# A graph layer on eight cores: the last 32 of 7168 rows move to 128 partitions as quarters, and ACT shares the final scaling

## The chip, the cores and the metric

One Trainium2 chip; the kernel runs as one program on all 8 of its cores, each with its own part of the result and no exchange between them. The time is the device time of the slowest core in microseconds (us). Engines: PE multiplies matrices (PEld loads its weights), DVE and ACT work on vectors, POOL is the general one, SP issues transfers (DMA).

## The reference

```python
def gnn(x, adj, W, b):                    # x is h below
    adj_hat = adj + eye(8192)
    d = 1.0 / sqrt(adj_hat.sum(axis=1))
    norm_adj = d[:, None] * adj_hat * d[None, :]
    return (norm_adj @ x) @ W.T + b

h = maximum(layernorm(x), 0.0)            # x: 8192 x 256, adj: 8192 x 8192, W: 256 x 256, f32
out = x + gnn(h, adj, W, b)
```

## The kernel before

Each core makes 1024 rows of the result (its own rows, `OT` = 8 tiles of 128). It needs d of all 8192 rows: d of its own rows it sums from its columns of the transposed matrix (`lane_sums`, POOL), for the other 7168 rows it reads the rows themselves, 56 tiles (`FT`) of 128 rows, each in chunks of 2048 columns (1 MB), six chunk buffers in a ring. A chunk of even number is summed by DVE (line 413), one of odd number by ACT (line 348), into `parts`; DVE adds the parts (line 458), POOL raises the total to the power -0.5 (line 336), DVE improves it by a Newton step (lines 419, 421) and makes the tile's scale. A buffer is loaded again by SP (line 239) as soon as its sum is done. So nearly 278 MB pass through each core.

The matrix product of tiles 0 to 51 goes through `m_ps`: ACT scales the tile's h by d (`dh`, line 380) and PE multiplies it with the tile's columns (line 475). The last four tiles (`LATE` = 52) take another way, so that little is left to do behind their sums: at tiles 50 and 51 PE turns their h (line 504) and multiplies it with W (line 513), ACT scales that by rstd (`g_late`, line 386); behind each tile's total DVE makes `dg` = g_late times d (line 429), and PE multiplies the tile's columns with it into `out_ps` (line 534, 8 matmuls for the 8 own tiles, 128 deep). `weighted(f)` (line 521) multiplies the collected m with W; PE does half 0 ahead of tile 52, half 1 between tiles 54 and 55.

The four chunks of tile 55 come as 2048, 2048, 1024, 1024 and 1024, 640, 384 columns (`LAST_PIECES`). Behind its eight matmuls, one by one, DVE multiplies by the own rows' d and adds x and bias (line 465), and SP stores in five parts, the last two of 128 KB (line 254).

The order on each engine is as written; engines wait for each other by semaphores only.

Of the kernel before, what the change touches and what calls it, by code (L numbers as in the profile page):

```python
# [13 lines left out]
P = 128  # L14
N = 8192
F = 256
FH = F // P
# [11 lines left out]
CHUNK = 2048  # L29
LAST_PIECES = [(CHUNK // 2, CHUNK // 2), (CHUNK // 2, CHUNK * 5 // 16, CHUNK * 3 // 16)]  # L30
WIDTHS = [[CHUNK] * (N // CHUNK)] * (FT - 1) + [[CHUNK] * (N // CHUNK - 2) + [w for s in LAST_PIECES for w in s]]
CHUNKS = [(tile, sum(w[:i]), width) for tile, w in enumerate(WIDTHS) for i, width in enumerate(w)]
FIRST_CHUNK = [sum(map(len, WIDTHS[:tile])) for tile in range(FT + 1)]
CHUNK_SLOTS = 6
PIECES_AT = FIRST_CHUNK[FT] - sum(map(len, LAST_PIECES))
# [26 lines left out]
LATE = FT - 4  # L62
T_DONE = 2 * max(q for q in range(PAIRS) if T_LOADS[q]) + 1
# [3 lines left out]
STORES = [(0, 2), (2, 4), (4, 6), (6, 7), (7, 8)]  # L67
# [12 lines left out]
def gnn_kernel(nc, x_rows, adj_rows, adj_cols, w_t, bias, out_rows):  # L80
# [3 lines left out]
    with ExitStack() as ctx:  # L84
# [8 lines left out]
        t_own = sb("t_own", [P, OT, OWN])  # L93
        x_ring = [sb(f"x_ring{s}", [P, GROUP, F]) for s in range(X_SLOTS)]
# [9 lines left out]
        ones = sb("ones", [P, 1])  # L104
        minus_half = sb("minus_half", [P, OT])
# [5 lines left out]
        parts = sb("parts", [P, FT, PARTS])  # L111
        total = sb("total", [P, FT])
        root = sb("root", [P, FT])
        newton_row = sb("newton_row", [P, FT])
# [3 lines left out]
        own_scale = sb("own_scale", [P, OT])  # L118

        h_turned = sb("h_turned", [P, FT - LATE, F])  # L120
        g_late = sb("g_late", [P, FT - LATE, F])
# [10 lines left out]
        own_sums_ps = banks[:, 7, 0:OT]  # L132
        bias_ps = banks[:, 4, 0:F]
        turned_ps = banks[:, 4:6, :]
        g_ps = banks[:, 6:8, :]
        out_ps = banks[:, :, 0:F]

# [32 lines left out]
        g_ready = sem("g_ready")  # L170
        m_by_act = sem("m_by_act")
# [3 lines left out]
        out_done = sem("out_done")  # L175
# [16 lines left out]
        def chunk_of(n):  # L192

            at, first = PIECE_PLACES[n - PIECES_AT] if n >= PIECES_AT else (n, 0)
            return chunk[at % CHUNK_SLOTS][:, first:first + CHUNKS[n][2]]

        def landed(n):

            if n >= PIECES_AT:
                return piece_in[n - PIECES_AT], 16  # L200
            return chunk_in[n % CHUNK_SLOTS], 16 * (n // CHUNK_SLOTS + 1)

# [3 lines left out]
        def _(sp):  # L206
# [12 lines left out]
            def load_t(pair):  # L219
# [14 lines left out]
            for n, (tile, first, width) in enumerate(CHUNKS):  # L234
                if n >= CHUNK_SLOTS:
# [3 lines left out]
                sp.dma_start(chunk_of(n), adj_rows[tile, :, first:first + width]  # L239
                             ).then_inc(landed(n)[0], 16)  # L240

                if n != FIRST_CHUNK[tile] + 3:
                    continue
# [8 lines left out]
            for first, behind in STORES:  # L252
                sp.wait_ge(result_ready, behind)
                sp.dma_start(out_rows[:, first:behind, :], x_own[:, first:behind, :]).then_inc(out_stored, 16)
# [3 lines left out]
        def _(pool):  # L258
# [21 lines left out]
            pool.memset(ones[:, :], 1.0)  # L280
            pool.memset(ones_row[0:1, :], 1.0)
            pool.memset(parts[:, 0:FT - 1, len(WIDTHS[0])], 1.0)
            pool.memset(parts[:, FT - 1, len(WIDTHS[-1]):len(WIDTHS[-1]) + 1], 1.0)
# [16 lines left out]
            def add_tiles(pair):  # L300
# [11 lines left out]
                pool.tensor_tensor(lane_sums[:, :], lane_sums[:, :], t_of(2 * pair + 1), ALU.add).then_inc(t_added, 1)  # L312
                pool.wait_ge(t_added, T_ORDER.index(pair) + 1)

            for pair in NORMS[-1]:
                normalise(pair)
            for tile in range(FT):
# [11 lines left out]
                if tile == OWN_SUMS_AT + 1:  # L329
# [3 lines left out]
                                       ALU.mult).then_inc(own_scale_ready, 1)  # L333

                pool.wait_ge(total_ready, tile + 1)
                pool.tensor_tensor(root[:, tile:tile + 1], total[:, tile:tile + 1], minus_half[:, 0:1],  # L336
                                   ALU.pow).then_inc(root_ready, 1)

        @block.scalar
        def _(act):  # L340
            def sum_chunks(tile, which):
                for i in which:
                    n = FIRST_CHUNK[tile] + i
                    if n % 2 == 0:
# [4 lines left out]
                                         accum_out=parts[:, tile, i:i + 1]).then_inc(act_summed, 1)  # L349
# [3 lines left out]
            for tile in range(FT):  # L353
                chunks = list(range(len(WIDTHS[tile])))
                sum_chunks(tile, chunks[:2])
                if tile == OWN_SUMS_AT + 2:
                    act.wait_ge(own_scale_ready, 1)
                    act.wait_ge(h_ready, NORM_ORDER.index(TILES // 2 - 1) + 1)
                    for k in range(OT):
                        nc.scalar.activation(h_own[:, k, :], h_own[:, k, :], ACT.Copy,  # L360
                                             scale=own_scale[:, k:k + 1]).then_inc(own_dh_ready, 1)
                if tile == TURN_AT + 1:
                    act.wait_ge(turned, 1)
                    for k in range(2):
                        last = nc.scalar.copy(h_turned[:, 2 * k:2 * k + 2, :],
                                              turned_ps[:, k, :].rearrange("p (a f) -> p a f", a=2))
# [15 lines left out]
                if tile == TURN_AT + 1:  # L382
                    act.wait_ge(g_made, 1)
                    for late in range(FT - LATE):
                        g = g_ps[:, late // 2, F * (late % 2):F * (late % 2) + F]
                        last = nc.scalar.activation(g_late[:, late, :], g, ACT.Copy,
                                                    scale=rstd[:, LATE + late:LATE + late + 1])
                    last.then_inc(g_ready, 1)

        @block.vector  # L390
        def _(dve):
# [15 lines left out]
            def sum_chunks(tile, which):  # L407
                for i in which:
# [4 lines left out]
                    nc.vector.tensor_reduce(parts[:, tile, i:i + 1], chunk_of(n), AX, ALU.add).then_inc(dve_summed, 1)  # L413
# [161 lines left out]
```

## Time and profile before

| | us |
|---|---|
| median of 3 runs (840.92 to 843.0) | 842.18 |
| the profiled execution | 843.42 |
| its span, core 7 (the cores: 838.7 to 841.3) | 841.3 |
| PE busy | 357.2 (42%) |
| DVE busy | 336.7 (40%) |
| POOL busy | 320.8 (38%) |
| ACT busy | 258.7 (31%) |
| transfers of SP's queue, share of 16 engines' span | 98.2% |

Times within the execution count from the span's start. A row of a timeline gives start, length, engine, line and operation, output and inputs with shapes, the count, and in brackets how long the engine stood idle before and what ended it; "128*128" is the weight's shape. An f32 matmul of the program is two matmul rows in the trace, each with a load of its weights, so 8 matmuls are x16. PEclk is the clock that PE was granted, 1.00 being 2.4 GHz and 0.50 being 1.2 GHz.

### The profile page before, as it was taken

To read this page: it belongs to the slowest core of one execution; us is meant where nothing else is said; L and a number is where in the kernel's file an instruction comes from. 1 tells how busy PE (TensorE), PEld (TensorE's weight loads), DVE (VectorE), ACT (ScalarE), POOL (GpSimd) and SP (SyncE) were. 2 spreads that over 40 slices of the span, in tenths; PEclk is the share of its full clock that TensorE was granted. 3 is DMA by queue.
4 is the path that set the end of the run, shared out by engine and by line. 5 is a ranking of instruction groups with operands and counts; after the bars stand their busy time and mean duration, and the time that the engine had idled before them with its cause. 6 is when DMAs were issued, how large, how long until landed. Compare 5 with 4: busy or idle time off the path is not lost.

```text
span 841.3 us, 2989 instructions; the slowest of 8 cores (838.7 to 841.3 us)
## 1 busy us (share of the span) xinstructions
PE 357.2 (42%) x618; PEld 155.8 (19%) x618; DVE 336.7 (40%) x477; ACT 258.7 (31%) x296; POOL 320.8 (38%) x403
## 2 busy tenths in 40 slices
PE   0253253333324322524334343435343345798646
PEld 0121021111111100101111111112111112333435
DVE  3334234234244333444334433334443344443545
ACT  1323223322332232233223333323332234433432
POOL 5544554542634375475642244134223422220000
PEclk9966756666766867757866786666667666799967
DMA  8999999999999999999999999999999999999994
GB/s 258 342 339 333 339 336 339 337 334 338 344 331 340 333 336 341 326 344 337 339 328 342 340 340 338 333 333 337 337 337 337 342 335 335 333 337 340 336 339 168
DMA packets 39332, 278.34 MB, mean 331 GB/s; under 512 B 4369, under 2 KB 4754, under 8 KB 5778
## 3 DMA queue, kind: packets, MB, share of 16 engines
q1 hardware_dynamic: 39314, 278.15, 98.2%
q14 instruction: 13, 0.11, 0.0%
q8 instruction: 5, 0.08, 0.0%
HBM read 277.09 MB, written 1.05 MB: 331 GB/s over the span
## 4 chain that ended last, share of the span: by engine, by line
DMA 85%; ACT 5%; issue 5%; POOL 2%; DVE 2%; PE 1%; SPq 0%; POOLq 0%; DVEq 0%
DMA chunk<-adj_rows 85%; ACT chunk L348 5%; DVE parts L413 1%; POOL lane_sums L312 1%; POOL lane_sums L311 1%; PE banks L534 1%; SPq L239 0%; POOL h_own L296 0%; POOL root L336 0%; DVE newton_row L419 0%; POOL rstd L270 0%; DVE stats L400 0%; POOLq L84 0%; DVE scale L434 0%; DVE newton_row L421 0%
## 5 line engine op out<-in xcount | busy, mean ns | idle before, releaser
L475 PE MATMUL banks<-t_tiles,dh 128*128 128x512 f32 x416 | 293.1, 870 | 453.3 <-ACT dh L380 453.3
L413 DVE TENSOR_REDUCE parts<-chunk 128x1 f32<-128x2048 f32 (+1 forms) x114 | 256.4, 2249 | 257.5 <-DMA chunk<-adj_rows 257.3
L348 ACT ACTIVATE chunk<-chunk 128x2048 f32<-128x2048 f32 (+1 forms) x113 | 213.7, 1891 | 440.2 <-DMA chunk<-adj_rows 440.2
L475 PEld LDWEIGHTS banks<-t_tiles,dh 128*128 128x128 f32 x416 | 114.4, 289 | 630.6 <-issue 620.6
L336 POOL TENSOR_TENSOR root<-total,minus_half 128x1 f32<-128x1 f32 x56 | 31.0, 554 | 327.3 <-DVE total L458 327.0
L458 DVE TENSOR_REDUCE total<-parts 128x1 f32<-128x5 f32 (+1 forms) x56 | 8.9, 158 | 157.6 <-ACT chunk L348 157.5
L311 POOL TENSOR_TENSOR lane_sums<-lane_sums,t_tiles 128x1024 f32<-128x1024 f32 x28 | 65.6, 2342 | 4.5 <-DMA t_tiles<-adj_cols 4.0
L312 POOL TENSOR_TENSOR lane_sums<-lane_sums,t_tiles 128x1024 f32<-128x1024 f32 x28 | 65.6, 2344 | 2.2
L296 POOL TENSOR_SCALAR x_ring<-x_ring,meanvar 128x256 f32<-128x256 f32 x56 | 63.7, 1146 | 2.9
L291 POOL TENSOR_SCALAR var_eps<-meanvar 128x2 f32<-128x2 f32 x32 | 7.3, 228 | 149.8 <-DVE meanvar L404 149.6
L380 ACT ACTIVATE dh<-x_ring,scale 128x256 f32<-128x256 f32 x52 | 26.4, 508 | 121.9 <-DVE scale L434 121.9
L419 DVE TENSOR_SCALAR newton_row<-root,total 128x1 f32<-128x1 f32 x56 | 15.3, 273 | 68.4 <-POOL root L336 68.4
L534 PE MATMUL banks<-dg,t_tiles 128*128 128x256 f32 x64 | 21.4, 508 | 16.5 <-DVE dg L429 16.5
L475 PE MATMUL banks<-t_own,h_own 128*128 128x512 f32 x64 | 28.1, 592 | 0.0
L400 DVE BATCH_NORM_STATS2 stats<-x_ring 128x6 f32<-128x256 f32 x56 | 20.8, 413 | 8.0 <-DMA x_ring<-x_rows 8.0
L270 POOL TENSOR_TENSOR rstd<-var_eps,minus_half 128x2 f32<-128x2 f32 x32 | 22.9, 715 | 2.7
L348 ACT ACTIVATION_READ_ACCUMULATOR chunk<-chunk 128x1 f32 x113 | 21.1, 186 | 0.0
L534 PEld LDWEIGHTS banks<-dg,t_tiles 128*128 128x128 f32 x64 | 16.4, 262 | 21.5 <-issue 18.2
L475 PEld LDWEIGHTS banks<-t_own,h_own 128*128 128x128 f32 x64 | 12.2, 190 | 15.3 <-issue 15.3
L434 DVE TENSOR_SCALAR scale<-root,newton_row,rstd 128x1 f32<-128x1 f32 x52 | 14.2, 273 | 1.9
L311 POOL TENSOR_TENSOR lane_sums<-lane_sums,t_own 128x1024 f32<-128x1024 f32 x4 | 9.4, 2352 | 0.3
L312 POOL TENSOR_TENSOR lane_sums<-lane_sums,t_own 128x1024 f32<-128x1024 f32 x4 | 9.4, 2349 | 0.3
(47 smaller groups left out, 110.8 us busy)
## 6 DMA issues: line engine op xcount, KB each, us to landing
chunk<-adj_rows SPq DMA_DIRECT2D x222, 1024.0 KB, 19.6
t_tiles<-adj_cols SPq DMA_DIRECT2D x28, 1024.0 KB, 20.0
x_ring<-x_rows SPq DMA_DIRECT2D x7, 1024.0 KB, 22.7
t_own<-adj_cols SPq DMA_DIRECT2D x4, 1024.0 KB, 22.1
chunk<-adj_rows SPq DMA_DIRECT2D x3, 512.0 KB, 15.5
x_own<-x_rows SPq DMA_DIRECT2D x1, 1024.0 KB, 25.5
out_rows<-x_own SPq DMA_DIRECT2D x3, 256.0 KB, 2.3
chunk<-adj_rows SPq DMA_DIRECT2D x1, 320.0 KB, 16.0
```

Source lines behind the costliest of these rows:

```text
L270: step(pool.tensor_tensor(out, v, minus_half[:, 0:n], ALU.pow))
L296: last = pool.tensor_scalar(h_of(tile), x[:, i + k, :], meanvar[:, tile, 0:1], 0.0, ALU.subtract, ALU.max)
L311: step(pool.tensor_tensor(lane_sums[:, :], lane_sums[:, :], t_of(2 * pair), ALU.add))
L312: pool.tensor_tensor(lane_sums[:, :], lane_sums[:, :], t_of(2 * pair + 1), ALU.add).then_inc(t_added, 1)
L336: pool.tensor_tensor(root[:, tile:tile + 1], total[:, tile:tile + 1], minus_half[:, 0:1], ALU.pow).then_inc(root_ready, 1)
L348: nc.scalar.activation(rows, rows, ACT.Copy, accum_out=parts[:, tile, i:i + 1]).then_inc(act_summed, 1)
L380: nc.scalar.activation(dh[:, tile % DH_SLOTS, :], h_of(tile), ACT.Copy, scale=scale[:, tile:tile + 1]).then_inc(dh_ready, 1)
L400: last = nc.vector.bn_stats(stats[:, 2 * pair + k, :], x[:, i + k, :])
L413: nc.vector.tensor_reduce(parts[:, tile, i:i + 1], chunk_of(n), AX, ALU.add).then_inc(dve_summed, 1)
L419: nc.vector.tensor_scalar(n, y, y, s, ALU.mult, ALU.mult).then_inc(newton_step, 1)
L475: last = nc.tensor.matmul(m_ps[:, IH * f + k, :], features[:, P * f:P * f + P], t_of(tile)[:, BANK * k:BANK * k + BANK], start=start, stop ...
L534: last = nc.tensor.matmul(out_ps[:, k, :], t_of(tile)[:, P * k:P * k + P], dg[:, tile % 2, :], start=False, stop=tile == FT - 1, skip_grou ...
```

## The change

The 56th row tile is cut in two: its first 96 rows stay a tile (now 96 deep) and come earlier; its last 32 rows follow as a 57th tile in which each row lies as four quarters of 2048 columns on four partitions, so 32 rows fill 128 partitions and one chunk buffer; it comes in pieces of 1024, 640 and 384 columns. The host lays out `rest_rows` and, for the matmuls, `rest_cols` (32 rows times 4 groups of 128 own rows, two halves) in that way. What follows from it:

- The four part sums of a row stand on four partitions. PE adds them with a matrix `comb` (ones where two partitions differ by a multiple of 32), and by that gives the total to all four. These one-column matmuls (`rest_total`) stand between the fourth and fifth matmul of the 96 rows.
- The 32 rows meet their columns in eight matmuls 32 deep, each on one quarter of the array's rows, four to a half.
- h of the last four tiles is scaled by rstd ahead of the turn (ACT, tile 50), h of the 32 rows is copied four times, g has a fifth tile.
- `weighted(1)` stands behind tile 53, not 54.
- For own tiles 2, 3, 6 and 7 (`BY_ACT`) PE adds (x + bias) / d to the sum as an identity matmul (`based`), so ACT only multiplies by d at the end; DVE keeps tiles 0, 1, 4, 5. Both wait for a whole half of the last matmuls. There are four stores of 256 KB, the last issued by ACT.
- Own row sums get eight more one-column matmuls for the 32 rows' columns; the last load of `t_tiles` is three transfers; POOL makes `comb` at the start.

```diff
+QUARTERS = 4
+REST = P // QUARTERS
+LAST_ROWS = P - REST
+ROWS_OF = [P] * (FT - 1) + [LAST_ROWS, P]
+REST_PIECES = [(CHUNK // 2, CHUNK * 5 // 16, CHUNK * 3 // 16)]
...
-STORES = [(0, 2), (2, 4), (4, 6), (6, 7), (7, 8)]
+BY_ACT = [2, 3, 6, 7]
+STORES = [(0, 2), (2, 4), (4, 6), (6, 8)]
...
+                if pair == PAIRS - 1:
+                    sp.dma_start(t_tiles[pair % T_SLOTS][:, 0, :], adj_cols[pair][:, 0:OWN]).then_inc(t_in[pair % T_SLOTS], 16)
+                    sp.dma_start(t_tiles[pair % T_SLOTS][0:LAST_ROWS, 1, :], adj_cols[pair][0:LAST_ROWS, OWN:2 * OWN]
+                                 ).then_inc(rest_in, 16)
+                    sp.dma_start(t_rest[:, :, :], rest_cols).then_inc(rest_in, 16)
+                    return
...
+            step(pool.memset(comb[:, :], 0.0))
+            for a in range(1 - QUARTERS, QUARTERS):
+                step(pool.affine_select(out=comb[:, :], in_=comb[:, :], compare_op=ALU.not_equal, fill=1.0,
+                                        base=REST * a, pattern=[[-1, P]], channel_multiplier=1))
...
+                if tile == TURN_AT:
+                    act.wait_ge(h_ready, NORM_ORDER.index(PAIRS - 1) + 1)
+                    for late in range(LATE, FT):
+                        last = nc.scalar.activation(h_of(late), h_of(late), ACT.Copy, scale=rstd[:, late:late + 1])
+                    last.then_inc(late_scaled, 1)
...
+                    for q in range(QUARTERS):
+                        last = nc.scalar.copy(h_rest[:, :, q, :], rest)
...
+                    for a, k in enumerate(BY_ACT):
+                        last = nc.scalar.activation(based[:, a, :], x_own[:, k, :], ACT.Copy, scale=own_root[:, k:k + 1])
+                    last.then_inc(based_ready, 1)
+            sum_chunks(FT, range(len(WIDTHS[FT])))
+            for a, k in enumerate(BY_ACT):
+                act.wait_ge(out_done[a // 2], OT // 2)
+                nc.scalar.activation(x_own[:, k, :], out_ps[:, k, :], ACT.Copy,
+                                     scale=own_d[:, k:k + 1]).then_inc(act_result, 1)
...
+            sum_chunks(FT, range(len(WIDTHS[FT])))
+            dve.wait_ge(rest_summed, 1)
+            nc.vector.tensor_copy(total[:, FT:FT + 1], rest_ps).then_inc(total_ready, 1)
+            scale_of(FT)
...
+            def rest_total():
+
+                nc.tensor.matmul(rest_ps, comb[:, :], share[:, :], start=False, stop=False, skip_group_check=True)
+                for i in range(len(WIDTHS[FT])):
+                    n = FIRST_CHUNK[FT] + i
+                    pe.wait_ge(act_summed if n % 2 else dve_summed, n // 2 + 1)
+                    last = nc.tensor.matmul(rest_ps, comb[:, :], parts[:, FT, i:i + 1],
+                                            start=False, stop=i == len(WIDTHS[FT]) - 1, skip_group_check=True)
+                last.then_inc(rest_summed, 1)
...
+                    if tile == FT - 1 and k == 3:
+                        rest_total()
...
-                if tile == FT - 2:
+                if tile == LATE + 1:
                     weighted(1)
+            pe.wait_ge(dg_ready, LATES)
+            for half in range(2):
+                for q in range(QUARTERS):
+                    lanes = slice(REST * q, REST * q + REST)
+                    nc.tensor.matmul(out_ps[:, QUARTERS * half + q, :], t_rest[lanes, half, :], dg[lanes, FT % 2, :],
+                                     start=False, stop=True, skip_group_check=True).then_inc(out_done[half], 1)
```

The order of PE at the program's end, from the products with W (x_ring holds m there) on, before:

```order
L521 MATMUL banks<-wt,x_ring 128x256 x8
L534 MATMUL banks<-dg,t_tiles 128x256 x24
L521 MATMUL banks<-wt,x_ring 128x256 x8
L534 MATMUL banks<-dg,t_tiles 128x256 x8
```

and of the changed kernel, where line 613 is `weighted`, 639 the late tiles, 647 the identity matmuls, 623 and 627 `rest_total`, and 655 the 32 rows:

```order
L613 MATMUL banks<-wt,x_ring 128x256 x8
L639 MATMUL banks<-dg,t_tiles 128x256 x8
L647 MATMUL banks<-t_own,ident 128x256 x4
L639 MATMUL banks<-dg,t_tiles 128x256 x8
L613 MATMUL banks<-wt,x_ring 128x256 x8
L639 MATMUL banks<-dg,t_tiles 128x256 x12
L623 MATMUL banks<-share,comb 128x1
L627 MATMUL banks<-parts,comb 128x1 x3
L639 MATMUL banks<-dg,t_tiles 128x256 x4
L655 MATMUL banks<-dg,t_rest 128x256 x8
```

The second product with W moved from ahead of tile 55 to behind tile 53, and eight matmuls stand behind those of tile 55, with four of one column in their midst.

The order of DVE from the sums of tile 55 on, before:

```order
L413 TENSOR_REDUCE parts<-chunk 128x1 x4
L458 TENSOR_REDUCE total<-parts 128x1
L419 TENSOR_SCALAR newton_row<-root,total 128x1
L421 TENSOR_SCALAR newton_row<-newton_row 128x1
L429 TENSOR_SCALAR dg<-g_late,root,newton_row 128x256
L465 SCALAR_TENSOR_TENSOR x_own<-banks,own_d,x_own 128x256 x8
```

and now (t_own holds g_late there; line 487 sums, 542 takes the total from PE, 550 is the final scaling):

```order
L487 TENSOR_REDUCE parts<-chunk 96x1 x4
L536 TENSOR_REDUCE total<-parts 96x1
L495 TENSOR_SCALAR newton_row<-root,total 96x1
L497 TENSOR_SCALAR newton_row<-newton_row 96x1
L505 TENSOR_SCALAR dg<-t_own,root,newton_row 96x256
L487 TENSOR_REDUCE parts<-chunk 128x1
L542 COPY total<-banks 128x1
L495 TENSOR_SCALAR newton_row<-root,total 128x1
L497 TENSOR_SCALAR newton_row<-newton_row 128x1
L505 TENSOR_SCALAR dg<-t_own,root,newton_row 128x256
L550 SCALAR_TENSOR_TENSOR x_own<-banks,own_d,x_own 128x256 x4
```

DVE's one sum of the 32 rows stands behind dg of the 96 rows, the chain from total to dg comes twice, and half of the eight scalings went to ACT.

## Rows read from the trace of the kernel before

**Rows 1.** The page's slices of core 7's span: bytes moved in each of 40
```profile
GB/s 258 342 339 333 339 336 339 337 334 338 344 331 340 333 336 341 326 344 337 339 328 342 340 340 338 333 333 337 337 337 337 342 335 335 333 337 340 336 339 168
```
**Rows 2.** The page's chain that ended last, by engine
```profile
DMA 85%; ACT 5%; issue 5%; POOL 2%; DVE 2%; PE 1%; SPq 0%; POOLq 0%; DVEq 0%
```
**Rows 3.** The timeline of core 7, the tail
```profile
828.55 4.38 PE L521 MATMUL banks<-wt,x_ring 128*128 128x256 f32 x16
...
828.97 1.06 ACT L348 ACTIVATE chunk<-chunk 128x1024 f32<-128x1024 f32 x1 [1.53 <-DMA chunk<-adj_rows]
...
830.21 1.84 DVE L413 TENSOR_REDUCE parts<-chunk 128x1 f32<-128x1024 f32 x2 [1.28 <-DMA chunk<-adj_rows]
...
832.09 0.16 DVE L458 TENSOR_REDUCE total<-parts 128x1 f32<-128x8 f32 x1
...
833.97 4.46 PE L534 MATMUL banks<-dg,t_tiles 128*128 128x256 f32 x16 [1.04 <-DVE dg L429]
834.87 4.08 DVE L465 SCALAR_TENSOR_TENSOR x_own<-banks,own_d,x_own 128x256 f32<-128x256 f32 x8 [1.05 <-PE banks L534]
```
**Rows 4.** Groups by line and shape, core 7: count, busy us, mean ns, idle before
```profile
L465 DVE SCALAR_TENSOR_TENSOR x_own<-banks,own_d,x_own 128x256 f32<-128x256 f32 x8 | 3.8, 484 | 1.3 <-PE banks L534 1.1
...
L413 DVE TENSOR_REDUCE parts<-chunk 128x1 f32<-128x1024 f32 x2 | 2.4, 1219 | 4.0 <-DMA chunk<-adj_rows 4.0
...
L493 PE MATMUL banks<-ones,lane_sums 128*128 128x1 f32 x16 | 1.8, 245 | 0.0
...
L483 PE MATMUL banks<-bias_row,ones_row 1*128 1x256 f32 x2 | 1.2, 696 | 8.8 <-DMA bias_row<-bias 8.8
...
L413 DVE TENSOR_REDUCE parts<-chunk 128x1 f32<-128x384 f32 x1 | 0.6, 554 | 0.1
```
**Rows 5.** The timeline of core 7, the start
```profile
1.17 0.29 POOL L277 TENSOR_SCALAR_AFFINE_SELECT ident<-ident 128x128 f32<-128x128 f32 x1 [0.24 <-POOL ident L276]
...
1.85 0.94 POOL L284 MEMSET lane_sums<- 128x1024 f32 x1
...
8.03 0.75 DVE L400 BATCH_NORM_STATS2 stats<-x_ring 128x6 f32<-128x256 f32 x2 [8.03 <-DMA x_ring<-x_rows]
```
**Rows 6.** The timeline of ACT, core 7, tile 51 to 52
```profile
787.84 1.91 ACT L348 ACTIVATE chunk<-chunk 128x2048 f32<-128x2048 f32 x1 [0.48 <-DMA chunk<-adj_rows]
```
**Rows 7.** The page's transfers: line, count, KB each, us from issue to landing
```profile
chunk<-adj_rows SPq DMA_DIRECT2D x222, 1024.0 KB, 19.6
...
out_rows<-x_own SPq DMA_DIRECT2D x3, 256.0 KB, 2.3
...
out_rows<-x_own SPq DMA_DIRECT2D x2, 128.0 KB, 2.0
```
**Rows 8.** Stretches, core 7: busy of PE, PEld, DVE, ACT, POOL; PEclk, DMA, GB/s
```profile
704.00:706.50 2.50, 2.49 (x18) 1.94 (x16) 1.75 (x1) 0.00 (x0) 0.00 (x0) 1.00 1.00 331
...
819.70:826.40 6.70, 3.50 (x8) 2.86 (x9) 3.19 (x5) 2.19 (x3) 0.55 (x1) 0.50 0.98 307
826.50:841.00 14.50, 10.89 (x41) 8.53 (x39) 7.83 (x15) 2.91 (x6) 0.55 (x1) 0.81 0.30 113
```
**Rows 9.** A stretch of core 1, the tail
```profile
827.60:837.00 9.40, 7.94 (x36) 6.37 (x34) 6.34 (x15) 1.98 (x4) 0.55 (x1) 1.00 0.19 71
```
**Rows 10.** The timeline of PE, core 7, tiles 53 and 54
```profile
810.43 6.68 PE L534 MATMUL banks<-dg,t_tiles 128*128 128x256 f32 x16 [8.12 <-DVE dg L429]
822.90 5.82 PE L534 MATMUL banks<-dg,t_tiles 128*128 128x256 f32 x16 [5.79 <-DVE dg L429]
```
**Rows 11.** The timeline of PE, core 4, behind the first product with W
```profile
795.78 4.51 PE L534 MATMUL banks<-dg,t_tiles 128*128 128x256 f32 x12 [3.06 <-DVE dg L429]
```
**Rows 12.** Stretches of core 4 on both sides of that pause
```profile
789.00:792.70 3.70, 3.67 (x16) 2.96 (x16) 2.08 (x1) 0.90 (x1) 0.00 (x0) 1.00 1.01 341
795.80:797.00 1.20, 1.20 (x3) 1.02 (x4) 1.20 (x1) 0.00 (x0) 0.00 (x0) 0.51 0.99 335
```
**Rows 13.** A stretch of core 3 in mid-program, a pause of PE
```profile
380.00:383.20 3.20, 0.00 (x0) 0.00 (x0) 1.25 (x4) 0.51 (x1) 1.80 (x3) 1.00 1.02 348
```

More of the change, by code:

```diff
@@ L62 @@
 LATE = FT - 4
+LATES = FT - LATE + 1
 T_DONE = 2 * max(q for q in range(PAIRS) if T_LOADS[q]) + 1
@@ L104, in gnn_kernel @@
         ones = sb("ones", [P, 1])
+        comb = sb("comb", [P, P])
+        share = sb("share", [P, 1])
         minus_half = sb("minus_half", [P, OT])
@@ L201, in landed, with g_ps @@
             return chunk_in[n % CHUNK_SLOTS], 16 * (n // CHUNK_SLOTS + 1)
+        def g_ps(late):
+            bank, half = (6 + late // 2, late % 2) if late < FT - LATE else (4, 0)
+            return banks[:, bank, F * half:F * half + F]
         block = ctx.enter_context(nc.Block())
@@ L383, in _ @@
                     act.wait_ge(g_made, 1)
[L384 to L387, printed above, removed]
+                    for late in range(LATES):
+                        rows = ROWS_OF[LATE + late]
+                        last = nc.scalar.copy(g_late[0:rows, late, :], g_ps(late)[0:rows, :])
                     last.then_inc(g_ready, 1)
+                    act.wait_ge(base_ready, 1)
+                    act.wait_ge(own_root_ready, 1)
+                    for a, k in enumerate(BY_ACT):
[6 more added lines that the diff above has]
+                                     scale=own_d[:, k:k + 1]).then_inc(act_result, 1)
+            first, behind = STORES[-1]
+            act.wait_ge(act_result, len(BY_ACT))
+            act.dma_start(out_rows[:, first:behind, :], x_own[:, first:behind, :]).then_inc(out_stored, 16)
         @block.vector
@@ L529, in _ @@
             weighted(0)
             for tile in range(LATE, FT):
+                rows = ROWS_OF[tile]
                 pe.wait_ge(t_in[tile // 2 % T_SLOTS], 16 * (tile // 2 // T_SLOTS + 1))
+                if tile == FT - 1:
+                    pe.wait_ge(rest_in, 32)
                 pe.wait_ge(dg_ready, tile - LATE + 1)
                 for k in range(OT):
[L534 to L535 removed]
@@ L536, in _ @@
-                    if tile == FT - 1:
-                        last.then_inc(out_done, 1)
-                if tile < FT - 1:
-                    last.then_inc(late_done, 1)
-                if tile == FT - 2:
-                    weighted(1)
+                    last = nc.tensor.matmul(out_ps[:, k, :], t_of(tile)[0:rows, P * k:P * k + P], dg[0:rows, tile % 2, :],
+                                            start=False, stop=False, skip_group_check=True)
+                    if tile == FT - 1 and k == 3:
+                        rest_total()
@@ new lines, in _ @@
+                last.then_inc(late_done, 1)
+                if tile == LATE:
+                    pe.wait_ge(based_ready, 1)
+                    for a, k in enumerate(BY_ACT):
+                        nc.tensor.matmul(out_ps[:, k, :], ident[:, :], based[:, a, :],
+                                         start=False, stop=False, skip_group_check=True)
+                if tile == LATE + 1:
+                    weighted(1)
+            pe.wait_ge(dg_ready, LATES)
[4 more added lines that the diff above has]
+                                     start=False, stop=True, skip_group_check=True).then_inc(out_done[half], 1)
```

123 lines of the change are left out of this document (82 added, 41 removed).

## The prediction

> **What bounds the kernel now.** I read the page's slices first, then its chain, then the end in order of time. Of the 40 slices all from the second to the last but one move 326 to 344 GB/s, the first 258, the last 168 [rows 1]. The chain that ended last is 85% transfers of adj_rows [rows 2]. So the span is a start, a stream at a fixed pace, and a tail after the last transfer. The change leaves the bytes of the stream as they are, and I cost the tail, on core 7, the slowest.
>
> The last piece (384 columns) lands at T = 831.50: DVE's pair of sums ends at 830.21 + 1.84 = 832.05 [rows 3], and the second takes 0.55 [rows 4]. The first matmul of the last tile starts at 833.97, or T + 2.47, of which 1.88 is the chain from the total at 832.09 over POOL's power, DVE's two Newton steps and dg. Eight matmuls, 16 passes since each f32 matmul runs as two, take 4.46 to 838.43; DVE's scalings trail them and end at 834.87 + 4.08 = 838.95 [rows 3]. Store and end bring the span to 841.3; the execution took 843.42, so 2.1 lies outside it. The median of the runs, 842.18, is 1.24 lower; I add the difference that I find to this median. About 0.3%, 2.5 us, is what a measurement of this kernel can tell from no change.
>
> **What is free.** The start: POOL writes a comb matrix with seven more selects of 0.29 us, a memset and their waits, some 3.3 us ahead of consts_ready, which came at about 2.8; DVE's first work waits for x until 8.03 [rows 5]. Only what went past 8.03 would cost, one for one. The middle: ACT gets four scalings of h (about 0.5 us each) at tile 50, four small copies and a fifth copy of g at 51, and four products for `based` after them. One chunk there waits only 0.48 us for its data [rows 6], so its sum comes about 2 us later, and with it SP's next issue behind that slot. The cover is the queue: a chunk lands 19.6 us after its issue [rows 7], five other slots stand ahead of it. Were that gone, the 2 us would count. Eight more one-column matmuls at the own sums and the split of the last t_tiles load into three transfers lie in the same cover, as PE and the queue both have it there.
>
> **The tail, step by step.** The last megabyte is now the 32 rows, in three pieces of 128 partitions. Before, the last megabyte (1024, 640 and 384 columns) began when the piece ahead of it had landed, at 828.97, where ACT starts its sum [rows 3]. So the 96 rows are complete at about T' = 828.97, 2.53 ahead of T, and not the 3.1 that the stream's 337 GB/s would give.
>
> 1. The 96 rows. Their pieces are three quarters as large, so the 1024 piece lands 0.97 and not 1.29 ahead of the last, while DVE's sum of it still takes 1.22 [rows 4]: 0.25 late. First matmul: 828.97 + 2.47 + 0.25 = 831.69, 2.28 us earlier than before. This is the whole gain.
> 2. PE does four of the eight matmuls: half of 4.46, to 833.9. I give depth 96 no gain over 128: even the one matmul of depth 1 over 256 columns, bias at the start, took 1.2 [rows 4], where one of depth 128 took 6.68/8 = 0.84 at 0.50 [rows 10].
> 3. Then PE itself, between the fourth and the fifth, sums the quarters: four one-column matmuls, eight passes. Sixteen such passes, of the own sums, took 1.8 [rows 4] at clock 1.00 [rows 8], so eight take 0.9 and at 0.81 1.1, to 835.05. Their inputs wait for nothing: ACT's 384 columns are done near T + 0.8 (DVE takes 0.55 for as many [rows 4]), DVE's 640, behind dg of the 96 rows in its order and between 0.55 and 1.22 long, near 832.4. Queued behind this step: matmuls five to eight. Waiting for it: DVE's copy of the total.
> 4. The total's chain is as long as before, 1.9, with a copy from PSUM (0.16, as the reduce) in the reduce's place: dg of the 32 rows at 836.95. PE's other four matmuls last to 837.25, so PE sets the start of the last eight.
> 5. Eight matmuls 32 rows deep. No row shows one. One after another they cost what full depth does, 4.46; with all four quarters at once a quarter, 1.1. I take neither end: the order gives quarter 0's two passes ahead of quarter 1's, and two passes on the same 32 rows can't share time, so the second pass of one quarter can lie under the first of the next only. That is nine pass times of 4.38/16 = 0.27 [rows 3]: 2.45, to 839.7. It is an inference from the order, nearer to neither row.
> 6. Scaling. Before, the end came one DVE operation (0.48) after the last matmul. Now a semaphore lets a whole half go, and each engine has two of its tiles: DVE 2 x 0.48 [rows 4], ACT two of about that size. The first half lies under the second half's matmuls. End 839.7 + 0.97 = 840.7, against 838.95: +1.75.
> 7. The last store is 256 KB and not 128: 2.3 us to land and not 2.0 [rows 7]: +0.3. ACT issues it itself while SP issues the pair before it. What a first transfer on ACT's queue costs no row shows; I take SP's price.
>
> With the clock as it was that is **+2.0**.
>
> 8. The clock. In the tail of before PE ran at 0.81 of 2.4 GHz; core 1, for one, had 1.00 there [rows 8, 9]. It had that because `weighted(1)` filled the time between tiles 54 and 55: 828.55 to 832.9, then a pause of only 1.04 [rows 3]. Where the pause ahead was 5.79, tile 54 began at 0.50, 1.2 GHz, and took 5.82; tile 53, after 8.12, took 6.68 [rows 8, 10]. The change moves `weighted(1)` to tile 53. Tile 54 then ends near 827.4 (4.46 long) to 828.7 (5.82), and the next matmul comes at 831.69: a pause of 3.0 to 4.3. Rows of such pauses go both ways: on core 4 a pause of 3.06 after a burst at 1.00 was followed by one at 0.51 [rows 11, 12]; on core 3 the clock stood at 1.00 all through one of 3.2 [rows 13]. If the burst starts at 0.50, four matmuls take 3.3 instead of 2.2 and the quarter sums up to 1.8 instead of 1.1: at most +1.8. Eight cores have eight chances to fall, and the slowest sets the time, with those that landed last deciding; I take +1.2. Sum: **+3.2**, 842.18 + 3.2 = **845.4 us**, and 846.6 for an execution like the profiled one.
>
> **A rule beside step 5.** The Trainium skill, TensorE: Matmul & The Clock Gate, in Part 3 (Packing small matmuls), states that four row tiles of depth 32 at 512 columns ran 3.07 times as fast as one after another. By that an estimate of step 5 is 4.46/3.07 = 1.45, and the sum +2.5 in place of +3.2; no row here shows it. Against the change speaks TensorEngine Tiling (Array Packing), Key Properties: changing the tiling mode drains the engine, so the first quarter could not start under the last full-depth matmul. The sum has them end to end anyhow.
>
> **Rivals.**
> - *The quarters run one after another.* Step 5 is 4.46, to 841.7, end of scaling 842.7: +3.75 and the store 0.3, so +4.0 with the clock kept and +5.9 with it lost: 846.2 to 848.0. For it: every matmul in this trace follows its forerunner at a full pass. Against: the eight stand on four separate groups of 32 partitions and write to eight separate banks.
> - *The quarters all run at once and the clock holds: not slower by more than can be told.* Step 5 is 1.1, to 838.35; the first half, ready at 837.8, keeps both engines until 838.8 and the second until 839.8: +0.85, store 0.3: +1.1, **843.3**, which is within 0.3%. It decides at step 8: as long as no late core starts tile 55 at 0.50, the total stays within 0.3% for every step 5 under 2.9. For it: nothing in the order ties one quarter to another. With the clock lost it is 844.5 to 845.1, on the edge.
> - *Two quarters at a time, but the clock kept on all late cores.* +2.0, 844.2.
> - *Faster.* It needs the rest's chain to be later than PE everywhere. From T on: sums 0.75, four one-column matmuls 0.9, chain 1.9, quarters 1.1, scaling 0.97 and the store's 0.3 more, 5.9, against 838.95 - 831.50 = 7.45: up to 1.5 us less, if matmuls five to eight of the 96 rows were not in the way. But they are: PE is busy from 831.69 to 837.25 by the rows. Even with step 5 at 1.1 it would need the 96 rows to land more than 1.1 us earlier than T'; and a gain of over 0.3% can't come from there at all, only from an earlier last landing.
>
> **Chances.** Forecast (two at a time, clock lost on a late core) 0.40, 845.4; one after another 0.19, 846.2 to 848; all at once 0.25, of which 0.05 with the clock lost beyond the bound; two at a time with the clock kept 0.12; a gain 0.04, of which 0.03 for an earlier last landing of over 2.5 us. The bound of 0.3% is 844.7. Slower: 0.40 + 0.19 + 0.05 = 0.64; same: 0.20 + 0.12 + 0.01 = 0.33; faster 0.03. The range runs from the all-at-once case less half the spread of the runs (they lie 2.1 apart), about 842.0, to no overlap with the clock lost, 848.2.
>
> **What would show it.** In the changed trace: the first matmul of tile 55 about 2.5 us ahead of the old place relative to the last landing (step 1; wrong if under 1.5); the one-column matmuls 0.9 to 1.8 long between the fourth and fifth (step 3); PE without a gap from there to the quarters (step 4; a gap means that the chain sets it); the last eight matmuls 2.2 to 2.7 long (step 5); last scaling near T + 9 to T + 10.5 against T + 7.45 now; granted clock of 0.5 at the start of tile 55 on some late core (step 8). I am wrong if the last landing itself moves by more than a microsecond, or if the tail after it is no longer than 9.8 us.

## The result and the profile after

| | before | after |
|---|---|---|
| median, us | 842.67 | 856.63 |
| lowest to highest of 6 runs | 840.92 to 843.27 | 855.44 to 857.29 |
| ratio to before | | 1.0166 [1.0153, 1.018] |
| profiled execution / its span | 843.42 / 841.3 (core 7) | 855.44 / 853.6 (core 1) |

Slower was forecast, but 14.0 us is over four times the 3.2 of the sum, and above the range. The page's slices of the changed kernel (DMA: busy tenths of the 16 engines, 21.3 us a slice) answer to [rows 1]:

```profile
DMA  9999999999999999999999999999999999999991
GB/s 261 339 338 339 340 341 334 341 337 335 341 337 333 341 344 336 344 333 337 337 339 341 334 341 332 342 340 336 334 343 330 334 338 338 341 339 336 342 216 63
```

The last slice but one moves 216 GB/s while the engines of the transfers are as busy as ever. Stretches of core 1 (columns as in [rows 8]; DMA share and GB/s stand last) say where that begins:

```profile
800.00:812.00 12.00, 4.66 (x15) 3.58 (x15) 5.48 (x6) 3.34 (x5) 0.55 (x1) 0.79 1.01 345
812.00:830.00 18.00, 10.16 (x35) 8.18 (x35) 5.48 (x6) 4.68 (x5) 0.55 (x1) 0.69 1.03 215
```

From 812 on, tile 55's pieces of 96 partitions are on their way. Its 3.15 MB at 215 instead of 340 GB/s take 14.6 us instead of 9.3. Here is the timeline of core 1 from there, answering to [rows 3]:

```profile
826.35 5.89 PE L639 MATMUL banks<-dg,t_tiles 128*128 128x256 f32 x16 [7.84 <-DVE dg L505]
...
836.85 0.19 ACT L402 ACTIVATION_READ_ACCUMULATOR chunk<-chunk 128x1 f32 x1
837.02 0.81 DVE L487 TENSOR_REDUCE parts<-chunk 128x1 f32<-128x640 f32 x1
837.18 0.52 ACT L402 ACTIVATE chunk<-chunk 128x384 f32<-128x384 f32 x1
837.25 3.39 PE L639 MATMUL banks<-dg,t_tiles 96*128 96x256 f32 x8 [5.01 <-DVE dg L505]
...
840.43 0.42 PE L623 MATMUL banks<-share,comb 128*128 128x1 f32 x2
840.72 1.42 PE L627 MATMUL banks<-parts,comb 128*128 128x1 f32 x6
842.00 3.76 PE L639 MATMUL banks<-dg,t_tiles 96*128 96x256 f32 x8
842.17 0.16 DVE L542 COPY total<-banks 128x1 f32<-128x1 f32 x1 [4.34 <-PE banks L627]
...
843.49 0.41 DVE L505 TENSOR_SCALAR dg<-t_own,root,newton_row 128x256 f32<-128x256 f32 x1
845.69 2.09 PE L655 MATMUL banks<-dg,t_rest 32*128 32x256 f32 x16
847.07 1.69 ACT L458 ACTIVATE x_own<-banks,own_d 128x256 f32<-128x256 f32 x4 [9.27 <-PE banks L655]
847.15 1.66 DVE L550 SCALAR_TENSOR_TENSOR x_own<-banks,own_d,x_own 128x256 f32<-128x256 f32 x4 [3.25 <-PE banks L655]
848.05 1.31 SPq L293 DMA_DIRECT2D out_rows<-x_own  x3
848.79 0.41 ACTq L462 DMA_DIRECT2D out_rows<-x_own  x1
```

ACT, free at 837.04, starts the last 384 columns at 837.18, so I take the last landing to be near 837.16, against 831.50. That is 5.7 of the 12.3 us by which the span grew. The other 6.6 are the tail: 853.6 - 837.16 = 16.4 against 9.8. (The two profiled executions lie 12.0 apart, the medians 14.0.) PE has no gap in it from 837.25 to 847.78, and all eight cores go through this work at the lower of the clock's two levels: six from the first matmul of tile 55 on, cores 1 and 5 from soon after it (0.52 and 0.54 over the stretch below). For core 0, which ends 0.2 earlier, it reads:

```profile
837.30:847.80 10.50, 10.29 (x40) 7.60 (x38) 1.84 (x7) 0.91 (x3) 0.55 (x1) 0.50 0.00 0
```

### The profile page after: what moved, and what is told of

It reads as the page before. It is cut to its first block, busy times and chain, and to the rows that moved or that the text cites. A ratio compares the mean times of both kernels' runs of the same rounds, so it can differ in the third digit from the quotient of the medians.

```text
span 853.6 us, 3140 instructions; the slowest of 8 cores (848.8 to 853.6 us)
## 1 busy us (share of the span) xinstructions
PE 374.7 (44%) x670; PEld 167.2 (20%) x670; DVE 336.0 (39%) x478; ACT 265.3 (31%) x317; POOL 323.7 (38%) x414
## 4 chain that ended last, share of the span: by engine, by line
DMA 81%; ACT 5%; POOL 4%; issue 3%; DVE 3%; PE 2%; SPq 0%; DVEq 0%; POOLq 0%
DMA chunk<-adj_rows 81%; ACT chunk L402 5%; DVE parts L487 2%; POOL lane_sums L359 1%; POOL lane_sums L355 1%; PE banks L639 1%; PE banks L560 1%; POOL h_own L340 1%; POOL root L366 0%; ACT h_own L414 0%; PE banks L583 0%; PE banks L580 0%; DVE newton_row L495 0%; POOL own_d L309 0%; POOL rstd L309 0%
## 5 line engine op out<-in xcount | busy, mean ns | idle before, releaser
L487 DVE TENSOR_REDUCE parts<-chunk 128x1 f32<-128x2048 f32 (+3 forms) x115 | 257.1, 2236 | 256.1 <-DMA chunk<-adj_rows 256.0
L402 ACT ACTIVATE chunk<-chunk 128x2048 f32<-128x2048 f32 (+3 forms) x115 | 215.3, 1872 | 442.7 <-DMA chunk<-adj_rows 442.0
L366 POOL TENSOR_TENSOR root<-total,minus_half 128x1 f32<-128x1 f32 (+1 forms) x57 | 31.6, 554 | 335.8 <-DVE total L536 329.2
L355 POOL TENSOR_TENSOR lane_sums<-lane_sums,t_tiles 128x1024 f32<-128x1024 f32 x28 | 65.6, 2342 | 4.3 <-DMA t_tiles<-adj_cols 3.5
L359 POOL TENSOR_TENSOR lane_sums<-lane_sums,t_tiles 128x1024 f32<-128x1024 f32 (+1 forms) x28 | 65.6, 2344 | 2.2
L495 DVE TENSOR_SCALAR newton_row<-root,total 128x1 f32<-128x1 f32 (+1 forms) x57 | 15.6, 273 | 69.8 <-POOL root L366 69.8
L639 PE MATMUL banks<-dg,t_tiles 128*128 128x256 f32 (+1 forms) x64 | 22.7, 528 | 21.4 <-DVE dg L505 21.4
L639 PEld LDWEIGHTS banks<-dg,t_tiles 128*128 128x128 f32 (+1 forms) x64 | 16.9, 272 | 26.3 <-issue 22.9
L402 ACT ACTIVATION_READ_ACCUMULATOR chunk<-chunk 128x1 f32 (+1 forms) x115 | 21.5, 187 | 0.0
L613 PE MATMUL banks<-wt,x_ring 128*128 128x256 f32 x32 | 9.0, 445 | 2.1 <-ACT x_ring L434 2.1
```

The lines of the kernel that those rows point to most:

```text
L355: step(pool.tensor_tensor(lane_sums[:, :], lane_sums[:, :], t_of(2 * pair), ALU.add))
L359: pool.tensor_tensor(lane_sums[0:rows, :], lane_sums[0:rows, :], t_of(2 * pair + 1)[0:rows, :], ALU.add).then_inc(t_added, 1)
L366: pool.tensor_tensor(root[0:rows, tile:tile + 1], total[0:rows, tile:tile + 1], minus_half[0:rows, 0:1], ALU.pow).then_inc(root_ready, 1)
L402: nc.scalar.activation(rows, rows, ACT.Copy, accum_out=parts[0:ROWS_OF[tile], tile, i:i + 1]).then_inc(act_summed, 1)
L487: nc.vector.tensor_reduce(parts[0:ROWS_OF[tile], tile, i:i + 1], chunk_of(n), AX, ALU.add).then_inc(dve_summed, 1)
L495: nc.vector.tensor_scalar(n, y, y, s, ALU.mult, ALU.mult).then_inc(newton_step, 1)
```

## The experiments

Each ratio is to the runs of before on the same chip (before took 832.5 to 842.7 on the chips used). The times are medians; a ratio is taken over all the runs, so it can lie a little beside the quotient of two medians. The theory after the result has two parts: the 96-row pieces are slow transfers (about 6 us), and `weighted(1)` in its new place costs the clock (most of the rest). The rivals: the address or the size of the pieces, the bunched stores, the sharing with ACT.

### Why the last landing moved

**e1_mid96**: 96 partitions in mid-program, in the kernel before.

```diff
+                r = 96 if 20 <= tile < 28 else P
-                sp.dma_start(chunk_of(n), adj_rows[tile, :, first:first + width]
+                sp.dma_start(chunk_of(n)[0:r, :], adj_rows[tile, 0:r, first:first + width]
```

> The kernel before, with the 32 loads of row tiles 20 to 27 on 96 partitions instead of 128: the last 32 rows of these tiles are left out (their partitions keep an older tile's numbers), 8 MB less of 277. Theory 1 (a transfer onto 96 partitions is slow, at the 215 GB/s that the changed kernel moves while its 96-row pieces are under way, against 338): 24 MB take 117 us in place of 32 MB in 99, about +17 us, and the stretch of these tiles shows some 215 GB/s with the DMA share still near 1. Rival (the later last landing has another cause, such as the longer middle work of ACT or the split loads, and 96 partitions move as fast as 128): 8 MB at 338 GB/s less, about -25 us.

856.29, ratio 1.028 [1.0226, 1.0333]: 23.5 us *slower* with 8 MB less to move.

**e6_mid1536**: on all partitions, but 1536 of 2048 columns: the same bytes as e1.

> The kernel before, with the 32 loads of row tiles 20 to 27 cut to 1536 of 2048 columns on all 128 partitions: as many bytes left out as in the run with 96 partitions (8 MB), the same number of transfers, 768 KB each, but rows of 6 KB on 128 partitions (the columns left out keep older numbers). Theory (96 partitions are what makes it slow): 340 GB/s all through, about -24 us. Rival (smaller transfers are slow as such, since each part of a transfer holds less): again 215 to 245 GB/s in that stretch, about +20 us.

825.72, ratio 0.9804 [0.9778, 0.983]: 16.7 faster. Pieces of 768 KB are not slow as such. (The 24 expected were not reached: from 330 to 420 the transfers stood idle for a part, with 307 GB/s at a share of 0.95.)

**e4_late_pitch**: the changed kernel, its 96 rows in a tensor of their own with another row pitch.

> The changed kernel with the 96 rows in a tensor of their own, whose rows lie 44032 bytes apart and not 33024, so that 6 rows span as many bytes as 8 rows did and the 16 parts of a transfer start at the same distances in memory as those of a 128-row transfer; still 96 partitions. Address theory (the 96-row pieces are slow since their parts read unluckily spaced addresses): last landing back at 831 to 832, time about -5 us. Partition theory (what counts is that they write to 96 partitions): no change, within 1 us.

845.87, ratio 1.0155 [1.0129, 1.018], as the changed kernel itself: not the address.

**e2_late128**: the changed kernel, tile 55 loaded on all 128 partitions, so with 1 MB more (the last 32 rows come twice).

```diff
-                source = ... else adj_rows[tile, 0:ROWS_OF[tile], first:first + width]
-                sp.dma_start(chunk_of(n), source)...
+                source = ... else adj_rows[tile, :, first:first + width]
+                sp.dma_start(chunk_of(n, P), source)...
```

> The changed kernel with the pieces of tile 55 loaded on all 128 partitions (its last 32 rows too, unused there, so they come twice; 1 MB more; the sums stay on 96). Theory 1 (96 partitions are slow): tile 55's 4 MB come at 338 GB/s in 12.4 us where 3 MB at 215 took 14.6, so the last landing goes from 837 to 838 to about 835, and the time falls by some 2 us in spite of the additional megabyte. Rival (another cause): the additional megabyte costs 3.1 us, last landing near 841, time +3.

842.26, ratio 1.0112 [1.0095, 1.0129]: some 4.5 us of the 14 back, although a megabyte more is moved. Its tail is as long as that of the changed kernel: on core 0 the last 384 columns have landed by 824.33 and the span ends at 840.8, 16.5 us later. PE's clock fell on all eight cores here too, so the fall doesn't need the slow pieces; core 0:

```profile
824.27 3.75 PE L639 MATMUL banks<-dg,t_tiles 96*128 96x256 f32 x8 [5.84 <-DVE dg L505]
```

(One load onto 96 partitions is left in this run and in the two built on it below: the last half of `t_tiles`, 384 KB. At 215 instead of 340 GB/s it would cost 0.7 us, an estimate.)

**e9_mid64** and **e10_mid112**: e1 with 64 and with 112 partitions.

> The kernel before, with the 32 loads of row tiles 20 to 27 on 64 of 128 partitions (the other half left out: 16 MB less). If the rate goes with the share of partitions written, about 338 x 64/128 = 170 GB/s in that stretch, the 16 MB that are left take as long as 32 did: about 0. If it is the odd count of 6 rows for each of 16 parts that is slow, and 4 rows are not, the rate stays near 338 and the time falls by some 48 us.

> The kernel before, with the 32 loads of row tiles 20 to 27 on 112 of 128 partitions (4 MB left out), 7 rows for each of 16 parts. If the rate goes with the share of partitions, about 296 GB/s: 28 MB take as long as 32 did, about 0. If counts that are no power of two are slow as such, 215 to 245 GB/s again: some +30 us. If only below some share anything is lost: -12 us.

837.31, ratio 1.0062 [1.0031, 1.0094], and 873.57, ratio 1.0489 [1.0455, 1.0523]. The same stretch of e2 (where these tiles are whole), e10, e1 and e9 in this order, DMA share and GB/s last:

```profile
330.00:420.00 90.00, 37.43 (x51) 14.78 (x52) 37.75 (x60) 27.25 (x31) 52.18 (x59) 0.67 1.00 341
```
```profile
330.00:420.00 90.00, 28.61 (x40) 11.22 (x40) 30.86 (x50) 21.55 (x25) 43.65 (x55) 0.66 1.02 231
```
```profile
330.00:420.00 90.00, 28.89 (x40) 11.12 (x40) 32.12 (x54) 24.46 (x27) 46.37 (x55) 0.65 1.01 232
```
```profile
330.00:420.00 90.00, 33.62 (x48) 12.95 (x48) 36.57 (x57) 28.76 (x32) 50.75 (x57) 0.70 1.02 193
```

All engines of the transfers are busy throughout. These are the slowest cores; over all eight, e10 moves 229 to 251, e1 228 to 241 and e9 193 to 227. 112 partitions do no better than 96, so the rate is not the share of partitions used.

**e13_spread112, e14_spread96, e15_spread128**: 112, 96 and all 128 rows in transfers of 16 rows that stand 8 partitions apart.

> The kernel before, where the loads of tiles 20 to 27 bring 112 of 128 rows as in e10_mid112 (16 rows of each tile are not summed), but onto lanes 0 to 6 of every run of 8 partitions, in seven transfers of 16 rows each, and not onto partitions 0 to 111 in one. Theory that the place is what costs (the rows of a transfer are shared out evenly, and on 96 or 112 neighbouring partitions the shares fall across groups of partitions, so that they get in each other's way): the stretch moves about 340 GB/s, and with 4 MB less the time is 10 to 13 us under before. Theory that it is the number of partitions or of rows, wherever they lie: the stretch is as slow as in e10, 223 to 241 GB/s, and the time about 40 us over before.

> The same with 96 rows on lanes 0 to 5 of every run of 8 partitions, in six transfers of 16 rows (32 rows of each of tiles 20 to 27 are not summed). Place: about 340 GB/s, 8 MB less, 20 to 25 us under before. Number: 215 to 245 GB/s as in e1, some 23 us over before.

> The control: the kernel before with all 128 rows of tiles 20 to 27, in eight transfers of 16 rows that stand 8 partitions apart, nothing left out. If transfers of 16 rows cost nothing of themselves: within 0.3% of before. If they do, this shows how much, and e13 and e14 are to be read against it.

863.81, 850.0 and 883.56, ratios 1.0361 [1.0315, 1.0407], 1.0202 [1.0181, 1.0223] and 1.0614 [1.0565, 1.0662]. The control with all rows is the slowest of them (243 GB/s in the same stretch), so such transfers are slow with nothing left out, and these three tell nothing between number and place.

**e16_mid64_at32** and **e17_mid64_again**: 64 rows in one transfer each, on partitions 32 to 95 and on 0 to 63.

```diff
+                lanes = slice(32, 96) if 20 <= tile < 28 else slice(0, P)
-                sp.dma_start(chunk_of(n), adj_rows[tile, :, first:first + width]
+                sp.dma_start(chunk_of(n)[lanes, :], adj_rows[tile, lanes, first:first + width]
```

> The kernel before, where the loads of tiles 20 to 27 bring 64 of 128 rows in one transfer, as in e9_mid64 (64 rows of each tile are not summed), but rows and partitions 32 to 95 and not 0 to 63. Number and size are those of e9; only the place differs. Theory of number or size: 175 to 202 GB/s in the stretch and a time some 5 us over before, as in e9. Theory of place, with the map of the Trainium skill, SBUF - State Buffer, Door 1 (the 16 ports by which transfers reach SBUF are picked by bits 2 to 4 and bit 6 of the partition): partitions 0 to 63 stand behind 8 ports, 32 to 95 behind all 16, four to each, so the stretch moves 320 to 345 GB/s and 16 MB less give a time 40 to 48 us under before.

> e9_mid64 once more, for the same chip and the same runs of before as e16: partitions 0 to 63, 64 rows of each of tiles 20 to 27 not summed. Both theories: 175 to 202 GB/s in the stretch, some 5 us over before.

809.63, ratio 0.9726 [0.971, 0.9742], and 837.1, ratio 1.0033 [1.0009, 1.0057]. A stretch of e16 and one of e17 inside these tiles:

```profile
322.00:340.00 18.00, 2.72 (x4) 1.20 (x5) 6.52 (x11) 6.30 (x8) 13.22 (x13) 0.52 0.98 345
340.00:360.00 20.00, 9.26 (x14) 3.33 (x12) 8.18 (x12) 5.21 (x7) 14.77 (x20) 0.76 0.80 262
```
```profile
330.00:440.00 110.00, 37.52 (x56) 14.49 (x56) 42.81 (x66) 31.15 (x35) 55.55 (x67) 0.70 1.02 195
```

The same number of rows, the same size, 32 partitions further on: 345 against 195 GB/s at a full DMA share. For 64 partitions it is the place. (From 340 on e16's transfers themselves stand idle, share 0.80: of the 80 us from 340 to 420 SP waits 60.7 for sums of DVE. So the gain is 23 us and not the 40 to 48 expected.)

### Why the tail grew

**e3_weighted_back**: the changed kernel with `weighted(1)` behind tile 54 again.

```diff
-                if tile == LATE + 1:
+                if tile == FT - 2:
                     weighted(1)
```

> The changed kernel with the second product with W back between tiles 54 and 55. Theory (the clock falls because that product no longer fills the pause ahead of tile 55; in the changed kernel all eight cores went through tile 55, the quarter sums and the last eight matmuls at 0.50): PE works from tile 54 to within 1 us of tile 55, the clock stays at 0.81 to 1.00 on most cores, tile 55's two halves take 1.9 to 2.2 each and not 3.2 to 3.7, the quarter sums 0.9 to 1.1 and not 1.6, the last eight about 1.1 and not 2.1: 3.5 to 5 us less. Rival (the clock falls in any case, or the product itself now delays tile 55): within 1 us of the changed kernel.

843.45, ratio 1.0128 [1.0108, 1.0147]: some 3.2 us back. The timeline of PE, core 1, in e3's profiled execution, with 840.17 the fastest of its four (the others took 843.2 to 844.0):

```profile
823.24 3.62 PE L613 MATMUL banks<-wt,x_ring 128*128 128x256 f32 x16
827.45 1.97 PE L639 MATMUL banks<-dg,t_tiles 96*128 96x256 f32 x8 [0.60 <-DVE dg L505]
829.25 0.28 PE L623 MATMUL banks<-share,comb 128*128 128x1 f32 x2
829.39 0.81 PE L627 MATMUL banks<-parts,comb 128*128 128x1 f32 x6
830.06 1.97 PE L639 MATMUL banks<-dg,t_tiles 96*128 96x256 f32 x8
832.02 1.15 PE L655 MATMUL banks<-dg,t_rest 32*128 32x256 f32 x16
```

The pause is 0.60 and not 5.01, the granted clock 1.00, and from the first matmul of tile 55 to the last of all it is 5.72 us and not 10.53. All eight cores kept the clock in this execution; what the slower three lost isn't shown.

**e12_move_only**: the kernel before with only that move.

> The kernel before with one edit: the second product with W behind tile 53 instead of tile 54. Theory (PE's clock falls in the pause that this leaves ahead of tile 55): tile 55's eight matmuls run at 0.50 on most cores, 6.7 us and not 3.7 to 4.5, on the slowest core +2 to +3 us. Rival (the clock fell for the new, thinner work of the changed kernel's tail, not for the pause): within 0.7 us of before.

834.68, ratio 1.002 [1.0011, 1.0029]: +1.6, a little under the 2 to 3 expected. PE of core 2, the slowest, meets tile 55 after a pause of 7.23 and takes 6.00 for it; the second row is its first microsecond (columns as above), at 0.50:

```profile
823.46 6.00 PE L534 MATMUL banks<-dg,t_tiles 128*128 128x256 f32 x16 [7.23 <-DVE dg L429]
```
```profile
823.46:824.46 1.00, 1.00 (x3) 0.82 (x4) 0.00 (x0) 0.00 (x0) 0.00 (x0) 0.50 0.00 0
```

It is so on all eight cores: tile 55 starts at 0.50 and takes 5.15 to 6.63. In the kernel before it starts at 1.00 on six cores and 0.81 on two, and takes 3.62 to 4.46. So the move alone costs the clock.

**e7_bunch**: the kernel before, four stores of 256 KB that all wait for the last scaling.

> The kernel before, with its stores made four of 256 KB, all waiting for the last scaling, so they start together. In the changed kernel 4.8 us pass from the last scaling to the end of the span, against 2.3 before; there the first half of the scaling came only some 0.7 us ahead of the second. If the bunching is the price: +2 to +2.5 us here. If it is ACT's queue: within 0.7 us of before.

844.14, ratio 1.0023 [1.0012, 1.0035]: +1.9. Its stores take 3.4 us from issue to landing, where those of 256 KB took 2.3 in [rows 7]; below it SP's three of the changed kernel:

```profile
out_rows<-x_own SPq DMA_DIRECT2D x4, 256.0 KB, 3.4
```
```profile
out_rows<-x_own SPq DMA_DIRECT2D x3, 256.0 KB, 3.2
```

**e8_share_only**: the kernel before, with ACT's half of the final scaling and its identity matmuls, all stores by SP.

> The kernel before with the shared final scaling alone: ACT multiplies own tiles 2, 3, 6 and 7, which PE has given (x + bias)/d by four identity matmuls behind tile 52; DVE keeps the others, both follow PE matmul by matmul, four stores of 256 KB, all by SP. The rows of before have DVE end 0.5 us behind the last matmul, so sharing has nothing to shorten but that: expected within 1 us of before, a little slower for the larger last store. If sharing were what costs in the changed kernel: +2 or more.

841.58, ratio 0.9991 [0.9979, 1.0002]: no difference.

**e5_both** and **e11_even**: the changed kernel with e2 and e3 together; and that with 1 MB of tile 20 not loaded, so that the bytes are those of before (part of tile 20 is then summed from old data).

> The changed kernel with both earlier edits: tile 55 loaded on all 128 partitions (1 MB more) and the second product with W back between tiles 54 and 55. If the two causes are separate, their gains against the changed kernel add: 14.0 us over before, less 4.5 and less 3.4, leaves about 6 us over before. If the clock only held in the run with the late landing because everything ended later there, the gains do not add, and it stays at 9 or more.

> The changed kernel with tile 55 on all 128 partitions and the second product with W back, and with the additional megabyte paid for: row tile 20's four loads bring 1536 of 2048 columns (1 MB left out there), so that as many bytes move as before. What the change is worth where its transfers run at full rate and the clock mostly holds: against 7.5 us over before with the additional megabyte, 3.1 less, so about +4; of this some 2 us are the bunched stores, the rest cores that still lose the clock. If the shorter tail were worth something net, below 0.

850.3, ratio 1.0089 [1.0062, 1.0116], and 838.87, ratio 1.0067 [1.0047, 1.0087]. e5 lies some 7.5 us over before, between its two expected outcomes: the clock fell on cores 5 and 6 all the same, so that e5 alone doesn't tell what the two repairs are worth together. In e11 it fell on core 5, whose PE had paused for 2.87, within tile 55 (1.97 for four matmuls, then 3.76):

```profile
819.18 1.97 PE L640 MATMUL banks<-dg,t_tiles 96*128 96x256 f32 x8 [2.87 <-DVE dg L506]
820.98 0.38 PE L624 MATMUL banks<-share,comb 128*128 128x1 f32 x2
821.22 1.42 PE L628 MATMUL banks<-parts,comb 128*128 128x1 f32 x6
822.50 3.76 PE L640 MATMUL banks<-dg,t_tiles 96*128 96x256 f32 x8
826.20 1.93 PE L656 MATMUL banks<-dg,t_rest 32*128 32x256 f32 x16
```

The length of the pause alone doesn't decide it: core 2 of e11 kept 1.00 after 3.02, core 6 of e5 lost it after 1.85. No kernel that does the whole work came out faster than before.

## Why the prediction missed

**The premise failed.** "The change leaves the bytes of the stream as they are" was true, and "a stream at a fixed pace" was read from [rows 1], which hold transfers onto 128 partitions only. The size of the pieces was counted (step 1), the partitions under them not. It is the line on which the text said it would be wrong: the last landing moved by 5.7 us. Among the rivals stood an earlier last landing, and none with a later one. A fault of the method: the diff showed a shape that no row of before showed, and unlike step 5 it got no bound.

Beside e16 stands a rule: the Trainium skill, SBUF — State Buffer, Door 1, has it that transfers reach SBUF by 16 ports of 8 partitions, where partitions 32 to 63 lie behind the same ports as 0 to 31 and the other eight ports begin at 64. Partitions 0 to 63 then fill half the ports, 32 to 95 all of them half. An estimate by this page is half of 341, 170 GB/s, for the first and 341 for the second; measured were 195, in a stretch that has also five whole loads onto 128 partitions beside 27 of 64, and 345, which agree. On 0 to 95, eight ports hold 8 partitions and eight hold 4; an estimate by this page is 96/128 of 341, 256 GB/s, and for 112, 298. Measured were 232 and 231, so for these the runs differ from the estimate, for 112 by over a fifth. So that 96 partitions are slow is shown, by e1 and e2; why they are slower than this estimate stays open.

**Step by step, on core 1.**
- The start and the middle, put at nothing, cost nothing up to tile 53 by the two traces: its matmuls begin at 808.39 to 811.21 on the eight cores before and at 807.66 to 810.25 now, on each core earlier. Core 7, against the 810.43 of [rows 10]:

```profile
808.23 5.79 PE L639 MATMUL banks<-dg,t_tiles 128*128 128x256 f32 x16 [5.41 <-DVE dg L505]
```

- Step 1 was right: the first matmul comes 0.1 after the last landing (0.19 forecast).
- Steps 2 and 3 missed by the clock only: 3.18 and 1.57 us (837.25 to 840.43 to 842.00), forecast 2.2 and 1.1. At 1.00, in e3, they take 1.80 and 0.81.
- Step 4 was right: dg of the 32 rows is ready at 843.90, PE gets to it at 845.69. The second four took 3.69, not 2.2.
- Step 5 took the wrong mechanism: the quarters run all at once, not two at a time. The eight took 2.09 at 0.50 and 1.15 at 1.00 (e3), where eight 96 deep take twice 1.80 to 1.97 at that clock: over 3 times as fast. In the prediction's pass times (0.42 at 0.50 by [rows 10]) 2.09 is five, where all at once would be four and the forecast had nine. The rival had 1.1. The 2.45 came near the 2.09 by luck, only because the clock was low. The packing figure that the prediction put beside this step (the Trainium skill, TensorE: Matmul & The Clock Gate, Part 3), 3.07 at 512 columns, is near the 3.1 to 3.4 that e3 shows at 256.
- Step 6 held: 847.78 to 848.81, 1.03 for 0.97. That ACT shares it made no difference in the kernel before (e8).
- Step 7 missed by its size: from the last scaling to the end 4.8 us (848.81 to 853.6), where before had 2.35 and 0.3 was added. The four stores of 256 KB are issued between 848.05 and 849.36, as the halves of the scalings end within 0.9 us of each other, and take 3.2 us to land (ACT's 4.0), where before had 2.3 and 2.0. e7 has only this bunching, and costs 1.9 on average.
- Step 8 had the mechanism and the sign, and the size was too small: +1.2 taken, +1.8 the bound. All eight cores fell, not some late ones, and e12 shows that the move of `weighted(1)` does that by itself. By steps 2 to 4 the loss against the forecast's 0.81 is 1.0 + 0.5 + 1.5 = 3.0 us on core 1. The bound had the clock back after the first half; instead it stayed at 0.50 to the end. The pause ahead was 5.01 on core 1, where 3.0 to 4.3 were forecast, in part since the 96 rows came late. Whether the shorter pause would have kept the clock no run shows; e2 and e12, without the slow pieces, paused for 5.0 to 8.3 and lost it on every core.

So over the forecast's tail of 11.8 (9.8 + 2.0): clock 3.0, stores 2.1, quarters -0.4, together 16.5 against 16.4 measured.

**What stays open.** e11, with tile 55 in whole transfers, even bytes and most clocks kept, is still 5.6 us slower. Of that, by core 1's tail in e11 (landing near 823.1, span 834.1: 11.0), some 1.2 is the tail; core 5's is 13.9 (819.2 to 833.1), but core 5 isn't the slowest; the rest isn't told apart. The profiled execution took 835.85, the fastest of six that reach up to 841.82, so its trace shows only a part of the 5.6. The moves in the middle that were costed at nothing were not run alone; the trace shows no loss up to tile 53.

## What to carry over

A stream's pace in the profile holds for the shapes that were in it. When a change gives a load fewer or other partitions, time that shape by itself, in mid-program, before any tail is worked out: here a quarter of the rows taken off made the transfer slower than the whole would have been. And a filler that stands in a pause of PE is not free to move: look what PE does in the pause afterwards, on all cores, and price the rest of the program at the lower clock. Last, an early end of several scalings together is not an early store: stores that start one by one behind the matmuls hide their time.

## What was not expected of the hardware

On the slowest cores, a load of 7/8 of the partitions moved 231 GB/s and one of 3/4 moved 232, both with all engines of the transfers busy, against 341 for all; 64 partitions moved 195 or 345 GB/s, depending on whether they began at 0 or at 32. Transfers of 16 rows each, 128 KB, moved 243 with nothing left out. And eight matmuls 32 deep on four quarters ran in 1.15 us, f32 with its two passes included.
